# Attention and the end of L0 in nine panels beside the gathers, with written-out loops

## The diff under test

Nodes are split into nine panels of 4, 4, 4, 4, 3, 2, 2, 1 and 1 chunks. For each panel the diff works out the group after which its L0 sums are complete (with a margin; otherwise the flag picks the other way), and gives its linear map, layer norm, transposes, queries and values to the units after that group. Attention is cut into 161 steps of up to 512 columns, each in a unit from three after the panel's, at most two in a unit: a new panel is scored as a source for the destinations of the panels before it, and as destinations for all sources so far. The build's loops are written out in Python instead of run as loops on the engines. The clamp goes to ACT (as Relu of 5 - s/8, and the exponential of 5 minus that; the lower bound is a maximum in the multiplication by the counts). The one-hot ring has 3 slots instead of 4, the counts one PSUM bank instead of two. The stage of attention by itself is gone, the end of L0 after the build is left for the general way alone, and the degrees' roots, the two biases and the clearing of the sums are in the block that ends L1.

```diff
-HOT = 4
+HOT = 3
...
+STEP = 512
+SR = 4
+CLIP = 5.0
+PANELS = ((0, 4), (4, 8), (8, 12), (12, 16), (16, 19), (19, 21), (21, 23), (23, 24), (24, 25))
...
+def group_of_last_edge(nodes):
+    if nodes >= NODES:
+        return NG - 1
+    share = nodes / NODES
+    most = EDGES * share + 7 * math.sqrt(EDGES * share * (1 - share)) + 64
+    return min(NG - 1, math.ceil(most / (GB * P)) - 1)
+DONE = [group_of_last_edge(c1 * P) for _, c1 in PANELS]
+AT = [2 * (g + 1) for g in DONE]
...
+def attention_steps():
+    steps, runs = [], []
+    for p, (c0, c1) in enumerate(PANELS):
+        blocks = [(d, min(STEP, c0 * P - d), c0, False) for d in range(0, c0 * P, STEP)]
+        blocks.append((c0 * P, LAST_W if c1 == CHUNKS else (c1 - c0) * P, 0, True))
+        for d, w, first, fresh in blocks:
+            per = STEP // w
+            for c in range(first, c1, per):
+                steps.append(Step(p, d, w, c, min(per, c1 - c), len(runs), c == first, c + per >= c1))
+            runs.append(Run(d, w, fresh, len(steps) - 1))
+    return steps, runs
...
+def steps_by_unit():
+    ready = [at + 3 for at in AT]
+    units, n = [], 0
+    while n < len(STEPS):
+        u = len(units)
+        now = sum(1 for s in STEPS[n:] if ready[s.panel] <= u)
+        ahead = [r - u for r in ready if r > u]
+        count = min(2, now, -(-now // ahead[0]) if ahead else 2)
+        units.append(range(n, n + count))
+        n += count
+    return units
...
+def bank_uses():
+    order = []
+    for u in range(SLOTS):
+        order += [("v", p) for p in panels_at(u, 3)]
+        order += [("score", n) for n in begun(u)]
+        order += [("lin", p) for p in panels_at(u, 0)]
+        order += [("qk", p) for p in panels_at(u, 2)]
+        order += [("turn", p) for p in panels_at(u, 1)]
+    return order
...
+                    def clamp(n):
+                        s = STEPS[n]
+                        act.wait_ge(scored, n + 1)
+                        if n >= SR:
+                            act.wait_ge(totaled, n - SR + 1)
+                        nc.scalar.activation(sc[:, n % SR, 0:s.m * s.w], shared_bank("score", n)[:, 0:s.m * s.w], ACT.Relu,
+                                             bias=five[:, 0:1], scale=-1.0 / 8.0).then_inc(clamped, 1)
+                    def exponential(n):
+                        s = STEPS[n]
+                        act.wait_ge(clamped, n + 1)
+                        nc.scalar.activation(sc[:, n % SR, 0:s.m * s.w], sc[:, n % SR, 0:s.m * s.w], ACT.Exp,
+                                             bias=five[:, 0:1], scale=-1.0).then_inc(exped, 1)
...
+                    def root(p):
+                        c0, c1 = PANELS[p]
+                        act.wait_ge(var_in, p + 1)
+                        nc.scalar.activation(stat[:, 4, c0:c1], stat[:, 2, c0:c1], ACT.Sqrt).then_inc(root_in, 1)
...
+                    for u in range(SLOTS):
+                        g = u // 2
+                        if u + 2 < UNITS:
+                            times_lo(u + 2)
+                        for n in begun(u):
+                            clamp(n)
+                        for n in begun(u):
+                            exponential(n)
+                        if u < UNITS:
+                            take(u)
+                        if u % 2 == 0 and g < NG:
+                            relu(g)
+                        for p in panels_at(u, 0):
+                            root(p)
+                        for p in panels_at(u, 1):
+                            take_turned(p)
+                        for p in panels_at(u, 2):
+                            upper_qk(p)
...
+                    def linear(p):
+                        pe.wait_ge(agg_in, min(SUBS * (DONE[p] + 1), NS))
+                        wait_for_bank("lin", p)
+                        c0, c1 = PANELS[p]
+                        for c in range(c0, c1):
+                            mm = pe.matmul(shared_bank("lin", p)[:, (c - c0) * (D + 2):(c - c0 + 1) * (D + 2)],
+                                           lhsT=agg[0:D + 3, c * P:(c + 1) * P], rhs=w_l0[:, :], start=True, stop=True)
+                        mm.then_inc(lin_mm, 1)
...
+                    for u in range(SLOTS):
+                        g = u // 2
+                        for p in panels_at(u, 3):
+                            values(p)
+                        if u < UNITS:
+                            counts(u)
+                        for n in begun(u):
+                            score(n)
+                        for p in panels_at(u, 0):
+                            linear(p)
+                        for p in panels_at(u, 2):
+                            queries(p)
+                        if u < UNITS:
+                            weights(u)
+                        if u % 2 == 1 and g < NG:
+                            sums(g)
+                        for p in panels_at(u, 1):
+                            turn(p)
+                        for n in begun(u - 1):
+                            total(n)
...
+                    def pick(n):
+                        s = STEPS[n]
+                        dve.wait_ge(exped, n + 1)
+                        dve.wait_ge(counts_taken, min(UNITS, -(-(s.d + s.w) // UW)))
+                        probs = sc[:, n % SR, 0:s.m * s.w].rearrange("p (m w) -> p m w", w=s.w)
+                        dve.scalar_tensor_tensor(probs, probs, math.exp(-CLIP), adj[:, s.c:s.c + s.m, s.d:s.d + s.w],
+                                                 ALU.max, ALU.mult).then_inc(picked, 1)
...
+                    def add_run(r):
+                        run = RUNS[r]
+                        dve.wait_ge(totaled, run.last + 1)
+                        if r:
+                            dve.wait_ge(added, r)
+                        into, of = agg[0:D + 1, run.d:run.d + run.w], sums_bank(r)[:, 0:run.w]
+                        if run.fresh:
+                            dve.tensor_copy(into, of).then_inc(added, 1)
+                        else:
+                            dve.tensor_tensor(into, into, of, ALU.add).then_inc(added, 1)
...
+                    for u in range(SLOTS):
+                        g = u // 2
+                        if u + 2 < UNITS:
+                            make(u + 2)
+                        for p in panels_at(u, 1):
+                            normalize(p)
+                        for n in begun(u - 2):
+                            if STEPS[n].last:
+                                add_run(STEPS[n].run)
+                        for n in begun(u - 1):
+                            pick(n)
+                        for p in panels_at(u, 3):
+                            take_values(p)
+                        for p in panels_at(u, 0):
+                            residual(p)
+                        if u < UNITS:
+                            lower(u)
+                        if u % 2 == 0 and g < NG:
+                            add_rows(g)
+                            destinations(g)
+                        if u % 2 == 1 and g < NG:
+                            add_sums(g, bases_of(g))
+                        for p in panels_at(u, 2):
+                            lower_qk(p)
+                    dve.wait_ge(added, len(RUNS))
...
-        dense_attention()
...
+                with when(pe, GENERAL):
+                    for c in range(CHUNKS):
+                        t = pe.matmul(ps[:, c * D:(c + 1) * D], lhsT=agg[0:D + 3, c * P:(c + 1) * P], rhs=w_l0[:, 0:D],
+                                      start=True, stop=True)
+                    t.then_inc(mm0, 1)
...
```

More of the change, by code:

```diff
@@ new lines @@
+LH_AFTER = (-1, -1, 0, 1, 2, 3, 3, 2, 4)
+LH_COLS = 1024
+PANEL_MAX = max(c1 - c0 for c0, c1 in PANELS)
+LAST_W = 64
+assert PANELS[-1] == (CHUNKS - 1, CHUNKS) and LAST_NODES <= LAST_W
+Step = namedtuple("Step", "panel d w c m run first last")
+Run = namedtuple("Run", "d w fresh last")
+def group_of_last_edge(nodes):
[4 more added lines that the diff above has]
+    return min(NG - 1, math.ceil(most / (GB * P)) - 1)
@@ new lines, with begun @@
+STEPS, RUNS = attention_steps()
+def steps_by_unit():
[9 more added lines that the diff above has]
+    return units
+AT_UNIT = steps_by_unit()
+SLOTS = max(len(AT_UNIT) + 2, 2 * NG)
+def begun(u):
+    return AT_UNIT[u] if 0 <= u < len(AT_UNIT) else range(0)
@@ new lines, in panels_at @@
+def panels_at(u, lag):
+    return [p for p, at in enumerate(AT) if at + lag == u]
+def bank_uses():
[7 more added lines that the diff above has]
+    return order
+BANK_USES = bank_uses()
+USE_OF = {use: q for q, use in enumerate(BANK_USES)}
@@ L511, in dve_setup @@
             link(dve.tensor_scalar(checks[0:1, 5:6], checks[0:1, 1:2], float(WD - 1), None, ALU.is_gt))
+            for p, (_, c1) in enumerate(PANELS[:-1]):
+                at = (DONE[p] + 1) * GB
+                last = dve.tensor_scalar(late[0:1, p:p + 1], numbers[0:1, at:at + 1], float(c1 * P), None, ALU.is_lt)
+            link(last)
```

(130 more changed lines are left out.)

505 lines of the change are left out of this document (229 added, 276 removed).

## What the kernel has to compute

```python
# L0
msg = jax.nn.relu(x[src] + edge_attr)
agg = jax.ops.segment_sum(msg, dst, num_segments=n)
x = layernorm(x + relu(((1.0 + eps) * x + agg) @ W.T + b))
# L1
qk = x @ qk_w.T + qk_b
v = x @ v_w.T + v_b
scores = jnp.clip(jnp.sum(qk[dst] * qk[src], axis=-1) / 8.0, -5.0, 5.0)
e = jnp.exp(scores - seg_max[dst])
attn = e / seg_sum[dst]
out = jax.ops.segment_sum(attn[:, None] * v[src], dst, num_segments=n)
h = layernorm(out @ o_w.T + o_b + x) * ln_g + ln_b
x = layernorm(x + h)
# L2: two weighted neighbour sums.  L3: mean neighbour sums of two linear maps, gated by attention
```

## Where the time went without the edit

| | before |
|---|---|
| median of three runs | 1832.5 us (1830.34 to 1849.16) |
| profiled execution | 1856.55 us, span 1854.8 us |
| PE / DVE / ACT / GpSimd busy over the span | 66% / 55% / 41% / 46% |
| mean granted TensorE clock | 0.781 |
| GpSimd, 806 indirect gathers | 800.9 us busy, the last at 1083.7 us |

### Profiler output for the unedited kernel

How to read it: one execution, slowest core, us unless ns; L and a number is a source line. 1 busy time by engine, 2 the same in 40 slices (tenths; PEclk the granted TensorE clock), 3 DMA queues, 4 the chain that set the end, 5 groups by cost and what they waited for, 6 DMA issues and landing times. The chain is left out here.

```text
span 1854.8 us, 27187 instructions
## 1 busy us (share of the span) xinstructions
PE 1221.2 (66%) x7492; PEld 873.3 (47%) x7493; DVE 1020.6 (55%) x2033; ACT 763.5 (41%) x1972; POOL 854.6 (46%) x844
## 2 busy tenths in 40 slices
PE   3566666666566666566666645999973775876780
PEld 2455555555455555455555533333342554556340
DVE  5876555555555555555555524999974001005448
ACT  0566555555555555555555402445430000002560
POOL 6777777777777777777777740000000001000000
PEclk8788877777777777777777755899976886885895
DMA  4343433333333333333333300000024984850000
GB/s 84 79 109 99 104 88 86 91 87 92 91 92 91 92 91 92 91 92 91 92 91 90 90 25 2 1 1 0 1 80 161 393 339 193 349 239 0 1 0 17
DMA packets 158782, 181.20 MB, mean 98 GB/s; under 512 B 128755, under 2 KB 131170, under 8 KB 155810
## 3 DMA queue, kind: packets, MB, share of 16 engines
q1 hardware_dynamic: 129920, 151.05, 24.2%
q0 software_dynamic: 26464, 28.43, 7.1%
q10 hardware_dynamic: 2242, 0.21, 0.1%
HBM read 138.27 MB, written 41.35 MB: 97 GB/s over the span
## 5 line engine op out<-in xcount | busy, mean ns | idle before, releaser
L229 POOL DMA_INDIRECT rows_b<-in_x,src_idx x806 | 800.9, 994 | 254.4 <-issue 245.3
L1053 ACT ACTIVATE hot_p<-hot_p,w_lo 128x128 f16<-128x128 f16 x1056 | 327.6, 388 | 218.9 <-DVE hot_p L1155 217.8
L1120 PE MATMUL ps<-hot_dst,msg_b 128*66 128x16 f32 x1612 | 161.7, 249 | 372.5 <-ACT msg_b L1061 367.8
L1109 PE MATMUL ps<-hot_key,hot_p 128*128 128x225 f16 x2112 | 347.9, 337 | 0.0
L1120 PEld LDWEIGHTS ps<-hot_dst,msg_b 128*66 128x66 f32 x1612 | 152.8, 194 | 398.3 <-issue 383.4
L1109 PEld LDWEIGHTS ps<-hot_key,hot_p 128*128 128x128 f16 x2112 | 266.3, 126 | 54.4
L1432 PE MATMUL ps<-wm,nodes 128*128 128x288 f16 x1100 | 174.7, 328 | 102.4 <-PEq L644 53.0
L1098 PE MATMUL ps<-hot_key,hot_p 128*128 128x225 f16 x1056 | 202.6, 353 | 6.2 <-DVE hot_key L1160 6.2
L1160 DVE TENSOR_TENSOR hot_key<-iota_key,key_two 128x678 f16<-128x678 f16 x352 | 180.4, 512 | 46.0 <-DVE hot_key L1160 25.2
L1432 PEld LDWEIGHTS ps<-wm,nodes 128*128 128x128 f16 x1100 | 117.7, 108 | 159.1 <-DMA wm<-weight_matrix 54.4
L1738 POOL MEMSET agg<- 128x3328 f32 x3 | 8.6, 2871 | 374.1 <-PEq L1743 215.1
(11 more groups left out here) (240 smaller groups left out, 1243.5 us busy)
## 6 DMA issues: line engine op xcount, KB each, us to landing
wm<-weight_matrix SPq DMA_DIRECT2D x22, 3600.0 KB, 12.2
weight_matrix<-w_out SPq DMA_DIRECT2D x88, 450.0 KB, 2.7
attr_b<-in_edge_attr SPq DMA_DIRECT2D x89, 288.0 KB
rows_b<-in_x,src_idx POOLq DMA_INDIRECT x806
x<-in_x SPq DMA_DIRECT2D x1, 768.0 KB
out<-x SPq DMA_DIRECT2D x2, 384.0 KB
arena<-in_src SPq DMA_DIRECT2D x1, 384.0 KB
arena<-in_dst SPq DMA_DIRECT2D x1, 384.0 KB
```

The source lines that it names most:

```text
L229: pool.indirect_dma_start(rows_b[:, g % RB, j, :], None, ins["x"], bass.IndirectOffsetOnAxis(ap=src_idx[:, t:t + 1], axis=0)).then_inc(gat ...
L1053: last = nc.scalar.activation(hot_p[:, s, 2, j, :], hot_p[:, s, 0, j, :], ACT.Copy, scale=w_lo[:, bass.ds(u * UT + j, 1)])
L1109: mm = pe.matmul(into, lhsT=hot_p[:, s, part, i * BT + j, :], rhs=cols, start=(j == 0 and part == 1), stop=(j == BT - 1 and part == 2))
L1120: mm = pe.matmul(ps_agg[:, j // SG, :], lhsT=msg_b[:, k % 2, j, :], rhs=hot_dst[:, k % 2, j, :], start=(j == 0), stop=(j % SG == SG - 1 or ...
```

## Forecast, written ahead of the run

GpSimd's gathers were taken to bound the build at 5.8 us a unit, with 282 us unhidden behind it. From 1832.5 us, minus 177 gained, plus 37 given back, it forecast 1692 us, range 1640 to 1755 us.

## On the chip

The edit saved 6.1% of the run time.

The changed kernel took 1734.2 us (median; 1732.93 to 1741.02), the kernel before 1840.83 us in the runs beside it; the ratio is 0.9392, 95% interval 0.9344 to 0.9441. The profiled execution took 1735.33 us, with a span of 1733.4 us, against 1854.8 us before.

A forecast was written before the change was run, and what follows sets the result against it.

The forecast's parts named there:

- what was given back: Build units with two steps, some 55: PE's load and four more ACT operations cost 0.7 us each, 35 to 40 us.
- what remained behind the gathers: After the last gather: 105 of 282 us stay, as remaining steps, the last panel's chain and empty blocks; gain 177 us.
- GpSimd sets the pace: Build up to the last gather: 806 indirect gathers, about 1.29 us each with issue, bring 176 units 5.8 us apart.
- the stretch of 282 us: From the last edge work on ACT (1086.8 us) to the next layer's first table load (1368.6 us): nothing is hidden.
- the last panel's chain: Behind the gathers: linear map, norm, transposes and queries of the last panel remain, some 20 us.
- 50 us of steps: Behind the gathers: some 30 of 161 steps remain, in 16 units of two, a step every 1.29 us.
- 35 us in which engines walk through blocks that aren't picked: Empty blocks before attention (ACT idle 19.5 us) and, about as long, before the end of L0: both stay, 35 us.
- The count of units: In the build: about 130 steps begin before unit 181, with some 55 units holding two steps.
- The strongest way to the other side: ACT table loads twice in each of 110 units with steps, units over 8 us, 1890 us; over 1% slower given 0.03.
- The clock rose: PE in units with two steps: 7.0 us of work at clock 0.78, or 5.5 us if the clock goes up.

## Review

### Why the kernel is faster, and which term of the prediction failed

The main cause of the gain: attention and the end of L0, which had stood by themselves behind the gathers, run mostly beside them. With all panels and steps put back behind the gathers, and everything else of the change kept, the kernel took 1877.8 us, 1.6% more than the kernel before; with them beside the gathers it took 1734.2 us. The placement is worth 143.6 us, and the rest of the change brings nothing by itself: it costs some 30 us.

The prediction was 1692 us, with a range of 1640 to 1755 us, and the measured 1734.2 us lies in the range, 42 us above the centre. That it lies no further off is in part luck: what was given back was 51 us more than forecast, and what remained behind the gathers was 26 us less. Point by point:

- It said that up to the last gather GpSimd sets the pace, at 5.8 us a unit, and that the stretch of 282 us behind it has nothing hidden. Right for the kernel before: with all panels and steps behind the gathers, the last gather was at 1080.3 us, as early as before the change (1083.7), and GpSimd waited for nothing but its own issue, but for 9.5 us at the start.
- It said that 105 of the 282 us remain: 20 us for the last panel's chain, 50 us of steps, 35 us in which engines walk through blocks that aren't picked. It is 79 us: 59 us from the last edge work (1174.4) to the last exponential (1233.0), and 20.2 us of ACT idle before the next layer's first table load. Both parts were too high; the walk through the blocks stood as one idle time of 20 us and not as two.
- It said that 37 us are given back, 0.7 us in each of 55 units with two steps, by PE's load, with ACT just short of full. This term failed. The last edge work came 88 us later than before the change, and the reason was another. In a unit with two steps PE was busy 5.8 us of 7.14 us (1054.6 to 1090.3 us, five units), and with one of the two score matmuls left out the kernel took 1736.3 us and a unit as long as ever. The pace came from a ring of waits through two engines that work in order: DVE makes a one-hot; ACT multiplies it, clamps, takes exponentials and copies; DVE subtracts what was copied, and only then makes the next one-hot. Before the change the ring was 4.46 us long and hid below the gathers' 5.8 us. After it, a unit took 4.96 us without steps, with the copy of the counts now ahead of the copy that DVE waits for, 6.22 us with one step's clamp and exponential in the ring, and 7.14 us with two.
- The count of units was off too. Of the 176 units of the build 33 have two steps and 56 have one, where the prediction had 55 with two and held those with one to be free. Those with one are also longer than the gathers' 5.8 us; up to 900 us the stretches without steps made up for it, and DVE kept the gathers waiting for less than 1 us in all. Units with two lost 1.3 us each and not 0.7. Besides, the nine late units beside a panel's own chain took 9.0 to 12.7 us, 30 us more in all than their neighbours' paces; no run took that chain away alone.
- The 88 us in the timeline: the last gather moved from 1083.7 to 1132.6 us, 33 us by more idle time and 16 us because the gathers themselves took longer (817.1 us instead of 800.9); and the units were 42 us behind it instead of 3, since gathers run up to four groups ahead.
- What shows the ring: with DVE's subtraction one unit later, so that it hardly waits for ACT any more (2.5 us in all instead of 267.7), the same work took 1678.9 us, 55 us less, and a unit of two steps 5.28 us. The last edge work came 57 us sooner; of the 30 us by which it was still later than before the change, 27 are slower gathers (828.1 us), as GpSimd then waited for DVE no more. With only the two copies on ACT swapped the kernel took 1703.5 us, and units with steps were shorter by 0.4 us, the length of a copy. With the exponential over a quarter of the columns it took 1704.4 us. With the clamp moved to DVE, so that ACT had 96 us less to do, it took 1785.6 us. ACT's load does not give that order, and the missing score matmul rules out PE's.
- The strongest way to the other side was a table load of ACT at each change between clamp and exponential. It did not come about: before the exponentials ACT loaded a table nine times, once behind each panel's square root, 1.28 us each. The Trainium skill, page "ScalarE: Activation LUTs", section "Table sets: the hidden batching unit", says that cheap functions such as relu and copy are in every set; this trace agrees, as L1218 (Relu), L1224 (Exp) and the copies follow each other without a load.
- The clock rose, as the prediction left open: 0.91 in the window from 900 to 1130 us, against 0.77 before the change from 500 to 900 us, with PE 75% busy instead of 64%. It did not set the pace: with one score matmul left out it was 1.00 from 620 to 645 us and 0.86 from 645 to 670 us, and units of one step took 6.2 us in both.

The nine table loads and as many loads for the roots are 23 us of ACT in all, 14 of the 18 (18 us) before the last edge work; no run took them out, so how much of the 88 us is theirs stays open.

### What to carry to other kernels

Before work is put beside a stage that another engine limits, look for the ring of waits that goes through the engines in it: its length in the timeline (one operation's start to its next start, with each wait ended by the other engine) is what has to stay under the limit. Here it was over the limit while no engine was more than 81% busy. Work added between the two points where the engines hand over counted for about its own length (1.26 us for a clamp and an exponential that take 1.33 us), and a matmul of PE beside the ring for nothing; so place work behind the handover, or let the consumer run one turn later. Here that reordering was worth another 55 us. Less work on an engine helped where it shortened the ring (30 us for the shorter exponential), did nothing on PE, and cost 51 us where the clamp went from ACT to the ring's other engine.

### What was not expected of the hardware

The indirect gathers took longer where the other engines were fuller. Their mean was 994 ns before, 989 ns with all panels and steps behind the gathers, 1014 ns after, and 1027 ns with the subtraction one unit later; in that last kernel from 1000 to 1110 us it was 1150 ns, with single ones over 2 us between ones of 0.94 us, in its timeline of GpSimd:

```profile
1025.34 0.94 POOL L322 DMA_INDIRECT rows_b<-in_x,src_idx  x1 [0.30 <-issue]
1026.59 2.08 POOL L322 DMA_INDIRECT rows_b<-in_x,src_idx  x1 [0.30 <-issue]
1028.97 0.94 POOL L322 DMA_INDIRECT rows_b<-in_x,src_idx  x1 [0.30 <-issue]
1030.22 1.25 POOL L322 DMA_INDIRECT rows_b<-in_x,src_idx  x1 [0.30 <-issue]
1031.78 2.21 POOL L322 DMA_INDIRECT rows_b<-in_x,src_idx  x1 [0.30 <-issue]
```

Over the kernel that is 828.1 - 800.9 = 27 us of GpSimd, and it is why the last gather of that kernel was still at 1110.6 us though it waited for nobody. The Trainium skill, page "SBUF — State Buffer", section "Who interferes with whom", says that GpSimd shares its port pair with DVE and is blocked by some DVE instructions. No run here shows whether that is the cause: in the same kernel DVE was 75% busy from 800 to 900 us and again from 1000 to 1100 us, and the gathers took 1025 ns in the first stretch and some 1150 ns in the second, and no run took DVE's work away. So the cause stays open.
